# Moving the cast of the gated state to its 16-bit high half from VectorE to ScalarE

## The chip, the core and the metric

The kernel runs on 1 core of one Trainium2 chip. The metric is the device time of one execution in microseconds (us). The engines are TensorE (PE, with its weight loads as PEld), VectorE (DVE), ScalarE (ACT), GpSimd (POOL) and SyncE (SP), which issues the transfers.

## What is computed

A batch of 64 graphs of 128 nodes with 256 features passes four layers, each followed by a residual sum and a layer norm. The first layer is a gated recurrent unit over the graph, three passes long; the change lies in it:

```
for _ in range(3):
    a_in  = einsum('nm,bmd->bnd', in_mat, h)
    a_out = einsum('nm,bmd->bnd', out_mat, h)
    av = concat([a_in, a_out], -1)
    z  = sigmoid(lin(av, w3) + lin(h, u3))
    r  = sigmoid(lin(av, w4) + lin(h, u3))
    hv = tanh(lin(av, w5) + lin(r * h, u5))
    h  = (1 - z) * h + z * hv
```

The other three layers are a normalized linear attention ("lin" below), a masked softmax attention of 8 heads ("att") and a graph attention with an additive score ("end"). Their details matter here only through the order in which the engines serve them.

## The kernel before, in words

The 64 graphs are cut into 16 groups of 4, so that a tile is 128 partitions by 512 columns. A matrix product takes both factors as two 16-bit halves: a high half (`_hi`, the value rounded to 16 bits) and a low half (`_lo`, what the rounding lost), and adds three products in PSUM (`mm3`, lines 517 to 519). So each operand that is computed on the chip costs one instruction for the high half and one for the low half.

The groups run as a pipeline of four layers. One body of the program serves four groups at once: the recurrent unit of group g+3, "lin" of g+2, "att" of g+1 and "end" of g. Bodies -2 and -1 fill the pipeline; a hardware loop runs 12 full bodies, one more full body follows without the load of a next group (so 13 bodies hold both "gru" and "end" steps), and three bodies drain. In a body every engine runs 99 steps in an order of its own, written out by hand: the strings in `MERGE` name for each engine which layer's next step comes next. There are no queues between the steps on an engine: an instruction that waits for a semaphore holds up all that stands behind it on that engine.

The steps of a pass of the recurrent unit, and the lines that the change and the prediction touch (line numbers of the kernel before):

- `reset`: PE finishes the reset gate in PSUM (two halves c = 0, 1 of the features); ACT takes tanh of it into `t_reset` (L768).
- `gated`: DVE forms `rh = (t_reset + 1) * h` in 32 bits (L930, signal `rh_f`) and casts it to `rhTs_hi` (L933, signal `rh_hi`), for c = 0 and then c = 1. POOL subtracts, `rhTs_lo = rh - rhTs_hi` (L457, signal `rh_lo`).
- `candidate`: PE waits for both halves of `rh_lo` and multiplies `rhTs` by `UH`. ACT takes tanh into `cand` (L778), POOL subtracts h (L462).
- `blend`: DVE forms the new state `hT` (L938, L941). `nodes`: PE transposes `hT` (L616), half by half, for the next pass.

Steps of the other layers that stand near `gated`: `h3` of "end", where ACT copies a graph's projected rows from PSUM to `h3f` (L718, a helper that records many copies), four times per body (`h3` 0 to 3); `edge`, where PE waits for all four copies (signal `h3_f`) before it transposes columns of `h3f` (L698); `score` of "att", four exponentials per step on ACT (L822); `x1T` and `q1T` of "lin" and `oT` and `k2T` of "att", each a PE tile, its high half on ACT (L718) and its low half on DVE (L860).

```
if step == "edge":                       # on PE
    wait(pe, h3_f, g, GB)
```

Of the kernel before, what the change touches and what calls it, by code (L numbers as in the profile page):

```python
# [20 lines left out]
ACT = mybir.ActivationFunctionType  # L21
# [7 lines left out]
KC = D // P  # L29
# [90 lines left out]
def build(nc, x, adj, w3_w, w3_b, u3_w, u3_b, w4_w, w4_b, w5_w, w5_b, u5_w, u5_b, Wq, Wk, Wv,  # L120
          w_qkv, w_proj, b_proj, ln_gamma, ln_beta, W3l, a3l, beta3l, out):
    ctx = ExitStack()
    with ctx:
        def sb(name, shape, dt=F32):
            return ctx.enter_context(nc.sbuf_tensor(name, shape, dt))

        def hilo(name, shape):
            return sb(name + "_hi", shape, F16), sb(name + "_lo", shape, F16)

        def sig(name, per_group, step=1, base=0):  # L130
            return Signal(ctx, nc, name, per_group, step, base)
# [24 lines left out]
        aTs, rhs_ = hilo("aTs", [P, KC, T]), hilo("rhTs", [P, KC, T])  # L156
        t_reset, t_update = sb("t_reset", [P, KC, T]), sb("t_update", [P, KC, T])
        cand, rh2 = sb("cand", [P, KC, T]), sb("rh2", [P, KC, T])
# [60 lines left out]
        r_ps, r_t, rh_f, rh_hi, rh_lo = (sig(n, 6) for n in ("r_ps", "r_t", "rh_f", "rh_hi", "rh_lo"))  # L219
# [64 lines left out]
        def wait(eng, s, g, k):  # L284
            eng.wait_ge(s.sem, s.at(g, k))

        def first(g):

            return isinstance(g, int) and g == 0
# [426 lines left out]
        def _(act):  # L716
            def scaled(dst, src_, scale, done):
                act.activation(dst, src_, ACT.Copy, scale=scale).then_inc(done.sem, 1)  # L718
# [28 lines left out]
            def gru(step, it, g):  # L747
                k0 = KC * it
                if step == "next_x":
                    if not (isinstance(g, int) and g == -1):  # L750
                        wait(act, a_ps, g, KC * ITERS)
                    wait(act, x_loaded, g + 1, 1)
                    for c in range(KC):
                        cs = slice(c * P, (c + 1) * P)
                        act.activation(hNs[0][:, :, cs], x_in[:, :, cs], ACT.Copy).then_inc(hN_hi.sem, 1)
                    for c in range(KC):
                        wait(act, xT_ps, g + 1, c + 1)
                        act.activation(hTs[0][:, c, :], SA[c][:, :], ACT.Copy).then_inc(hT_hi.sem, 1)
                    for c in range(KC):
                        act.activation(xT[:, c, :], SA[c][:, :], ACT.Copy).then_inc(hT0.sem, 1)  # L760
                if step == "spread":
                    for c in range(KC):
                        wait(act, a_ps, g, k0 + c + 1)
                        scaled(aTs[0][:, c, :], SA[c][:, :], 1 / ADJ_SCALE, a_hi)
                if step == "reset":
                    for c in range(KC):
                        wait(act, r_ps, g, k0 + c + 1)
                        act.activation(t_reset[:, c, :], SG[c][:, :], ACT.Tanh, bias=gru_bias[:, 0, c:c + 1],  # L768
                                       scale=0.5 / W_SCALE).then_inc(r_t.sem, 1)
                if step == "update":  # L770
                    for c in range(KC):
                        wait(act, z_ps, g, k0 + c + 1)
                        act.activation(t_update[:, c, :], SG[c][:, :], ACT.Tanh, bias=gru_bias[:, 1, c:c + 1],  # L773
                                       scale=0.5 / W_SCALE).then_inc(z_t.sem, 1)
                if step == "candidate":
                    for c in range(KC):
                        wait(act, c_ps, g, k0 + c + 1)
                        act.activation(cand[:, c, :], SA[c][:, :], ACT.Tanh, bias=gru_bias[:, 2, c:c + 1],  # L778
                                       scale=1 / W_SCALE).then_inc(c_t.sem, 1)
                if step == "state" and it + 1 < ITERS:  # L780
                    for c in range(KC):
                        wait(act, h_new, g, k0 + c + 1)
                        act.activation(hTs[0][:, c, :], hT[:, c, :], ACT.Copy).then_inc(hT_hi.sem, 1)  # L783
                if step == "nodes" and it + 1 < ITERS:
                    for c in range(KC):
                        wait(act, hN_ps, g, k0 + c + 1)
                        act.activation(hNs[0][:, :, c * P:(c + 1) * P], SA[c][:, :].rearrange("p (b d) -> p b d", b=GB),
                                       ACT.Copy).then_inc(hN_hi.sem, 1)

            def layers(step, k, g):  # L790
# [56 lines left out]
                elif step == "elu":  # L847
# [3 lines left out]
                    act.activation(e3[:, :, :], m3[:, :, :], ACT.Exp).then_inc(e3_f.sem, 1)  # L851

            run_all(act, "act", gru, layers, gnn_weights, rest_weight)


        @block.vector
        def _(dve):
            def low(dst, src_, scale, hi, done):

                dve.scalar_tensor_tensor(out=dst, in0=src_, scalar=scale, in1=hi, op0=ALU.mult, op1=ALU.subtract)\  # L860
                    .then_inc(done.sem, 1)
# [56 lines left out]
            def gru(step, it, g):  # L918
                k0 = KC * it
                h = xT if it == 0 else hT  # L920
                if step == "spread":
                    for c in range(KC):
                        wait(dve, a_hi, g, k0 + c + 1)
                        low(aTs[1][:, c, :], SA[c][:, :], 1 / ADJ_SCALE, aTs[0][:, c, :], a_lo)
                if step == "gated":
                    if it == 0 and not first(g):
                        wait(dve, ln_lin["ln_out"], g - 1, GB)
                    for c in range(KC):
                        wait(dve, r_t, g, k0 + c + 1)
                        dve.scalar_tensor_tensor(out=rh2[:, c, :], in0=t_reset[:, c, :], scalar=1.0, in1=h[:, c, :],  # L930
                                                 op0=ALU.add, op1=ALU.mult).then_inc(rh_f.sem, 1)
                        wait(dve, rh_f, g, k0 + c + 1)
                        dve.tensor_copy(rhs_[0][:, c, :], rh2[:, c, :]).then_inc(rh_hi.sem, 1)  # L933
                if step == "blend":
                    for c in range(KC):
                        wait(dve, d_f, g, k0 + c + 1)
                        wait(dve, z_t, g, k0 + c + 1)
                        dve.scalar_tensor_tensor(out=diff[:, c, :], in0=t_update[:, c, :], scalar=1.0,  # L938
                                                 in1=diff[:, c, :], op0=ALU.add, op1=ALU.mult).then_inc(u_f.sem, 1)
                        wait(dve, u_f, g, k0 + c + 1)  # L940
                        dve.scalar_tensor_tensor(out=hT[:, c, :], in0=diff[:, c, :], scalar=0.5, in1=h[:, c, :],  # L941
                                                 op0=ALU.mult, op1=ALU.add).then_inc(h_new.sem, 1)
                if step == "nodes":
                    for c in range(KC):
                        cs = slice(c * P, (c + 1) * P)
                        t = SA[c][:, :].rearrange("p (b d) -> p b d", b=GB)
                        if it + 1 < ITERS:
                            wait(dve, hN_hi, g, k0 + KC + c + 1)
                            dve.tensor_tensor(hNs[1][:, :, cs], t, hNs[0][:, :, cs], ALU.subtract)\
                                .then_inc(hN_lo.sem, 1)  # L950
                        else:
                            wait(dve, x_kept, g, 1)
                            wait(dve, hN_ps, g, k0 + c + 1)
                            dve.tensor_tensor(gru_out[:, :, cs], t, x_keep[:, :, cs], ALU.add).then_inc(y0.sem, 1)  # L954
# [4 lines left out]
            def layers(step, k, g):  # L959
# [138 lines left out]
                elif step == "elu":  # L1098
# [5 lines left out]
                                             op0=ALU.add, op1=ALU.add).then_inc(y3_f.sem, 1)  # L1104

            run_all(dve, "dve", gru, layers, gnn_weights, rest_weight)


# [23 lines left out]
```

## Time and profile before

| | |
|---|---|
| median of 3 runs | 1706.05 us (1702.96 to 1707.72) |
| the profiled execution, its own time | 1706.61 us |
| its span, first to last instruction | 1704.8 us |
| mean granted TensorE clock | 0.924 |
| DMA, mean over the span | 33 GB/s |

The span is what the trace covers; the other 1.81 us of the execution lie around it. Engines overlap, so their busy times do not add up. A wait on an engine that is not the one which sets the pace at that place costs nothing, and the pace is set by different engines in different stretches of a body. Busy time of PE counts matmuls as they are modelled, so that it can be full while the array runs at its lower clock.

### The profile page before, as it was taken

What the parts mean: (1) busy time and instruction counts of PE and PEld (TensorE: products, weight loads), DVE (VectorE), ACT (ScalarE), POOL (GpSimd) and SP (SyncE); (2) the same over time, 40 slices, a digit from 0 to 9 for tenths busy, and PEclk for the clock granted to TensorE, in tenths of its full rate; (3) what the DMA queues carried; (4) which work ended last, traced back from release to release, by engine and by line L of the source; (5) the groups of instructions that cost most, each with busy time, mean ns of one, the idle gap of its engine ahead of it and who ended that gap; (6) DMA issues with size and microseconds to landing.
All of it is one profiled execution on the core that took longest, in us unless ns stands there. A gap on an engine that the chain in (4) does not pass through costs nothing. (4 is left out here: it accounts for less than half of the span.)

```text
span 1704.8 us, 31350 instructions
## 1 busy us (share of the span) xinstructions
PE 1440.6 (85%) x10657; PEld 905.5 (53%) x10657; DVE 1423.7 (84%) x2891; ACT 922.5 (54%) x2447; POOL 748.4 (44%) x535
## 2 busy tenths in 40 slices
PE   6778999899998989898999989898998989865533
PEld 3444555556565656556565656555564656544321
DVE  4555779899898989899899999898999999977663
ACT  3334565747384655647384756647483746534421
POOL 2344244464535364463536363553635353613221
PEclk9888999999999999999999999999999999977755
DMA  5000202020101102020101102020201102010100
GB/s 153 1 26 1 63 1 63 2 73 2 52 21 37 37 0 74 0 74 0 55 19 38 36 0 74 0 74 0 61 12 42 32 8 54 1 50 13 38 13 12
DMA packets 61470, 55.88 MB, mean 33 GB/s; under 512 B 8688, under 2 KB 60400, under 8 KB 61424
## 3 DMA queue, kind: packets, MB, share of 16 engines
q1 hardware_dynamic: 61424, 55.28, 11.8%
q8 instruction: 27, 0.44, 0.1%
q14 instruction: 19, 0.16, 0.0%
HBM read 21.70 MB, written 8.39 MB: 18 GB/s over the span
## 5 line engine op out<-in xcount | busy, mean ns | idle before, releaser
L457 POOL TENSOR_TENSOR rhTs_lo<-rh,rhTs_hi 128x512 f16<-128x512 f32 x96 | 129.9, 1354 | 453.2 <-DVE rhTs_hi L933 453.2
L822 ACT ACTIVATE ex<-sm,nmax 128x128 f32<-128x128 f32 x512 | 197.8, 389 | 28.3 <-DVE nmax L1037 28.2
L474 POOL TENSOR_TENSOR rstd<-vareps,half 128x4 f32<-128x4 f32 x80 | 93.3, 1167 | 137.1 <-DVE vareps L972 135.4
L616 PE MATMUL SA<-ident,hT 128*128 128x128 f32 x384 | 60.7, 289 | 70.4 <-DVE hT L941 46.2
L467 POOL TENSOR_TENSOR hTs_lo<-hT,hTs_hi 128x512 f16<-128x512 f32 x64 | 74.7, 1187 | 95.5 <-ACT hTs_hi L783 95.5
L860 DVE SCALAR_TENSOR_TENSOR pTs_lo<-ST,pTs_hi 128x512 f16<-128x512 f32 x128 | 83.5, 683 | 28.8 <-ACT pTs_hi L718 28.7
L1034 DVE TENSOR_TENSOR sm<-ST,no_edge 128x512 f32<-128x512 f32 x128 | 87.6, 684 | 23.9 <-PE ST L668 21.9
L517 PE MATMUL SG<-aTs_hi,WR_hi 128*128 128x512 f16 x192 | 78.6, 409 | 33.2 <-DVE aTs_lo L860 33.1
L517 PE MATMUL SA<-adjT_hi,hNs_hi 128*128 128x128 f16 x384 | 84.7, 250 | 21.5 <-DVE rh L954 16.9
L718 ACT ACTIVATE aTs_hi<-SA 128x512 f16<-128x512 f32 x96 | 57.3, 598 | 81.4 <-PE SA L519 79.0
L462 POOL TENSOR_TENSOR cand<-cand,hT 128x512 f32<-128x512 f32 x64 | 84.0, 1320 | 37.4 <-ACT cand L778 36.9
L938 DVE SCALAR_TENSOR_TENSOR cand<-t_update,cand 128x512 f32<-128x512 f32 x96 | 86.3, 899 | 13.3 <-POOL cand L462 13.3
L822 ACT ACTIVATION_READ_ACCUMULATOR ex<-sm,nmax 128x1 f32 x512 | 96.6, 189 | 0.0
L1037 DVE TENSOR_REDUCE nmax<-sm 128x4 f32<-128x512 f32 x128 | 87.8, 686 | 4.4
L616 PEld LDWEIGHTS SA<-ident,hT 128*128 128x128 f32 x384 | 42.1, 145 | 91.9 <-issue 61.7
L768 ACT ACTIVATE t_reset<-SG,gru_bias 128x512 f32<-128x512 f32 x96 | 63.1, 686 | 42.6 <-PE SG L519 42.4
L718 ACT ACTIVATE x2Ts_hi<-ST 128x512 f16<-128x512 f32 x64 | 36.3, 594 | 92.0 <-PE ST L639 60.5
L519 PE MATMUL SA<-adjT_hi,hNs_lo 128*128 128x128 f16 x384 | 85.7, 252 | 0.0
L518 PE MATMUL SA<-adjT_lo,hNs_hi 128*128 128x128 f16 x384 | 85.3, 251 | 0.0
L773 ACT ACTIVATE t_update<-SG,gru_bias 128x512 f32<-128x512 f32 x96 | 63.9, 684 | 34.5 <-PE SG L519 34.2
L778 ACT ACTIVATE cand<-SA,gru_bias 128x512 f32<-128x512 f32 x96 | 64.5, 692 | 29.6 <-PE SA L519 29.6
L519 PE MATMUL SG<-aTs_hi,WR_lo 128*128 128x512 f16 x192 | 79.5, 414 | 0.0
(253 smaller groups left out, 5270.9 us busy)
## 6 DMA issues: line engine op xcount, KB each, us to landing
x_in<-in_x SPq DMA_DIRECT2D x16, 512.0 KB, 5.1
x_keep<-in_x SPq DMA_DIRECT2D x16, 512.0 KB, 4.5
qst<-q2s_hi SPq DMA_DIRECT2D x128, 64.0 KB, 2.0
kst<-k2s_hi SPq DMA_DIRECT2D x128, 64.0 KB, 2.0
out_x<-y_end SPq DMA_DIRECT2D x16, 512.0 KB, 3.2
qst<-q2s_lo SPq DMA_DIRECT2D x64, 64.0 KB, 2.0
kst<-k2s_lo SPq DMA_DIRECT2D x64, 64.0 KB, 2.0
ex<-in_L_gnn_w_qkv SPq DMA_DIRECT2D x1, 768.0 KB, 6.0
```

The source lines that it names most:

```text
L457: pool.tensor_tensor(rhs_[1][:, c, :], rh2[:, c, :], rhs_[0][:, c, :], ALU.subtract)\
L462: pool.tensor_tensor(diff[:, c, :], cand[:, c, :], h[:, c, :], ALU.subtract)\
L474: pool.tensor_tensor(rstd[:, k, :], vareps[:, k, :], half[:, 0:GB], ALU.pow)\
L517: pe.matmul(dst, lhsT[0], rhs[0], start=first, stop=False, skip_group_check=again)
L518: pe.matmul(dst, lhsT[0], rhs[1], start=False, stop=False, skip_group_check=again)
L519: return pe.matmul(dst, lhsT[1], rhs[0], start=False, stop=last, skip_group_check=again)
L616: r = pe.transpose(SA[c][:, b * N:(b + 1) * N], hT[:, c, b * N:(b + 1) * N], ident[:, :])
L718: act.activation(dst, src_, ACT.Copy, scale=scale).then_inc(done.sem, 1)
L822: r = act.activation(ex[:, k % 4, j * N:(j + 1) * N], sm[:, k % 2, j * N:(j + 1) * N], ACT.Exp, bias=nmax[:, k, j:j + 1], accum_out=rsum[: ...
L938: dve.scalar_tensor_tensor(out=diff[:, c, :], in0=t_update[:, c, :], scalar=1.0, in1=diff[:, c, :], op0=ALU.add, op1=ALU.mult).then_inc(u_ ...
L1034: dve.tensor_tensor(smv, t[:, :].rearrange("p (h m) -> p h m", h=HC), mb, ALU.add)\
L1037: dve.tensor_reduce(out=nmax[:, k, :], in_=smv, op=ALU.max, axis=AX.X, negate=True)\
```

## The change

The two casts leave DVE's `gated` step. ACT, whose order already named the step `gated` but had nothing to do in it, now waits there for each half of `rh_f` and writes `rhTs_hi` by a copying activation. Nothing else changes: the same semaphores, the same buffers, and the same four `MERGE` strings.

```
@@ in ACT's gru steps, between "reset" and "update" @@
+                if step == "gated":
+                    for c in range(KC):
+                        wait(act, rh_f, g, k0 + c + 1)
+                        act.activation(rhs_[0][:, c, :], rh2[:, c, :], ACT.Copy).then_inc(rh_hi.sem, 1)
@@ in DVE's "gated" @@
                         dve.scalar_tensor_tensor(out=rh2[:, c, :], in0=t_reset[:, c, :], scalar=1.0, in1=h[:, c, :],
                                                  op0=ALU.add, op1=ALU.mult).then_inc(rh_f.sem, 1)
-                        wait(dve, rh_f, g, k0 + c + 1)
-                        dve.tensor_copy(rhs_[0][:, c, :], rh2[:, c, :]).then_inc(rh_hi.sem, 1)
```

Where the two copies come to stand decides who is behind them. In pass 1 of a full body ACT's order is, before (the four exponentials L822 are `score` 4, the `h3f` row is the copy of graph 3, the next exponentials are `score` 5):

```order
L822 ACTIVATE ex,rsum<-sm,nmax 128x128 x4
L282 REGISTER_ALU
L718 ACTIVATE h3f<-SE 128x258
L285 REGISTER_ALU
L822 ACTIVATE ex,rsum<-sm,nmax 128x128 x4
```

and after (four lines were added above, so L822 has become L826):

```order
L826 ACTIVATE ex,rsum<-sm,nmax 128x128 x4
L773 ACTIVATE rhTs_hi<-rh 128x512 x2
L282 REGISTER_ALU
L718 ACTIVATE h3f<-SE 128x258
L285 REGISTER_ALU
L826 ACTIVATE ex,rsum<-sm,nmax 128x128 x4
```

The copies stand ahead of the last `h3f` copy and of `score` 5. On DVE the same place of pass 1 reads before (the last `nmax` belongs to `score` 5):

```order
L1037 TENSOR_REDUCE nmax<-sm 128x4
L930 SCALAR_TENSOR_TENSOR rh<-t_reset,hT 128x512
L933 CAST rhTs_hi<-rh 128x512
L930 SCALAR_TENSOR_TENSOR rh<-t_reset,hT 128x512
L933 CAST rhTs_hi<-rh 128x512
L285 ISA
L1072 CAST h3s_hi<-h3f 128x1024
```

and after:

```order
L1039 TENSOR_REDUCE nmax<-sm 128x4
L934 SCALAR_TENSOR_TENSOR rh<-t_reset,hT 128x512 x2
L285 ISA
L1074 CAST h3s_hi<-h3f 128x1024
```

The two products now follow each other directly. In pass 0 the copies stand on ACT behind the second `k2T` copy and ahead of the second `x1T` copy:

```order
L718 ACTIVATE k2s_hi<-ST 128x512
L773 ACTIVATE rhTs_hi<-rh 128x512 x2
L282 REGISTER_ALU
L718 ACTIVATE x1Ts_hi<-SL 128x512
L777 ACTIVATE t_update<-SG,gru_bias 128x512 x2
```

Before, only a register instruction stood between that `k2s_hi` and `x1Ts_hi`. In pass 2 the copies stand directly behind the two tanh of the reset gate and ahead of the first `oT` copy. PE's, POOL's and SP's rows are the same in both.

## Rows read from the trace of the kernel before

**Rows 1.** The page, busy time and share of the span by engine.

```profile
PE 1440.6 (85%) x10657; PEld 905.5 (53%) x10657; DVE 1423.7 (84%) x2891; ACT 922.5 (54%) x2447; POOL 748.4 (44%) x535
```

**Rows 2.** Stretches of one body: length, busy PE, PEld, DVE, ACT, POOL, granted clock, DMA.

```profile
847.50:940.00 92.50, 86.36 (x667) 55.36 (x666) 86.06 (x180) 56.78 (x152) 46.89 (x33) 0.96 0.13 34
...
1035.50:1131.00 95.50, 86.98 (x666) 55.00 (x664) 87.80 (x180) 56.89 (x152) 46.54 (x33) 0.96 0.12 33
```

**Rows 3.** Waits, PE's longest: us in total, times, longest.

```profile
PE SA L616 <- DVE hT L941: 46.2, 53, 3.3
```

**Rows 4.** By tile and line: duration in ns, shortest, median, longest; first, last.

```profile
L933 DVE CAST rhTs_hi<-rh x96: 426/428/1267, 33.2 to 1479.7; 128x512 f16<-128x512 f32 x96
...
L783 ACT ACTIVATE hTs_hi<-hT x64: 621/628/635, 44.5 to 1464.5; 128x512 f16<-128x512 f32 x64
```

**Rows 5.** Timeline, pass 1 of one body: start, us, engine, line, what.

```profile
781.88 0.69 DVE L1037 TENSOR_REDUCE nmax<-sm 128x4 f32<-128x512 f32 x1
782.48 0.68 DVE L930 SCALAR_TENSOR_TENSOR rh<-t_reset,hT 128x512 f32<-128x512 f32 x1
783.20 0.43 DVE L933 CAST rhTs_hi<-rh 128x512 f16<-128x512 f32 x1
...
792.83 0.69 DVE L1034 TENSOR_TENSOR sm<-ST,no_edge 128x512 f32<-128x512 f32 x1 [0.88 <-PE ST L668]
...
782.75 0.18 ACT L822 ACTIVATION_READ_ACCUMULATOR ex<-sm,nmax 128x1 f32 x1
782.84 0.36 ACT L718 ACTIVATE h3f<-SE 128x258 f32<-128x258 f32 x1
...
783.34 0.62 PE L698 MATMUL SE<-ident,h3f 128*128 128x128 f32 x4
...
789.81 0.38 PE L517 MATMUL SA<-rhTs_hi,UH_hi 128*128 128x512 f16 x1
...
785.61 1.54 POOL L457 TENSOR_TENSOR rhTs_lo<-rh,rhTs_hi 128x512 f16<-128x512 f32 x1 [0.36 <-DVE rhTs_hi L933]
```

**Rows 6.** Timeline, pass 0 of the same body.

```profile
752.35 0.60 ACT L718 ACTIVATE x1Ts_hi<-SL 128x512 f16<-128x512 f32 x1 [1.14 <-PE SL L639]
752.85 0.59 ACT L718 ACTIVATE k2s_hi<-ST 128x512 f16<-128x512 f32 x1
756.69 0.60 ACT L718 ACTIVATE x1Ts_hi<-SL 128x512 f16<-128x512 f32 x1 [3.25 <-PE SL L639]
...
760.57 0.60 ACT L718 ACTIVATE q1s_hi<-SL 128x512 f16<-128x512 f32 x1 [0.48 <-PE SL L519]
...
754.98 1.16 POOL L457 TENSOR_TENSOR rhTs_lo<-rh,rhTs_hi 128x512 f16<-128x512 f32 x1 [0.36 <-DVE rhTs_hi L933]
...
756.49 0.38 PE L517 MATMUL SA<-rhTs_hi,UH_hi 128*128 128x512 f16 x1
...
761.54 0.67 DVE L860 SCALAR_TENSOR_TENSOR q1s_lo<-SL,q1s_hi 128x512 f16<-128x512 f32 x1
...
765.01 0.63 PE L616 MATMUL SA<-ident,hT 128*128 128x128 f32 x4 [0.70 <-DVE hT L941]
```

**Rows 7.** Timeline, pass 2 of the same body.

```profile
814.36 0.69 ACT L768 ACTIVATE t_reset<-SG,gru_bias 128x512 f32<-128x512 f32 x1 [1.19 <-PE SG L519]
...
817.82 0.60 ACT L718 ACTIVATE x2Ts_hi<-ST 128x512 f16<-128x512 f32 x1 [2.29 <-PE ST L682]
...
818.45 0.69 DVE L860 SCALAR_TENSOR_TENSOR x2Ts_lo<-ST,x2Ts_hi 128x512 f16<-128x512 f32 x1 [1.05 <-ACT x2Ts_hi L718]
...
820.21 0.38 PE L517 MATMUL SA<-rhTs_hi,UH_hi 128*128 128x512 f16 x1
```

**Rows 8.** Short stretches of the same body, columns as in rows 2.

```profile
796.50:799.10 2.60, 1.11 (x8) 0.83 (x8) 2.56 (x5) 2.60 (x9) 0.06 (x1) 1.00 0.00 0
807.30:809.90 2.60, 0.05 (x2) 0.04 (x2) 2.60 (x4) 0.00 (x0) 1.03 (x1) 1.00 0.00 0
810.10:813.50 3.40, 3.40 (x9) 1.18 (x8) 2.21 (x4) 1.74 (x2) 0.00 (x0) 0.50 0.00 0
```

## Prediction

> **What bounds the kernel now.** I read first the page's busy times, then the stretches by body, then PE's waits, and last the timelines of the three `gated` places in one body. The busy times name two candidates: PE and VectorE are both busy for about 85% of the span, ScalarE for 54% [rows 1]. So ScalarE looks like the right place for more work. But a share is a mean over stages, and the question is who waits for whom at the three places where a cast stands. The stretches by body show that neither engine fills a body: of 95.5 us PE is busy for 86.98 and VectorE for 87.80 [rows 2]. Some 8 us of each are waits on other engines, so a body is a chain that changes hands. PE's longest wait is for the new state `hT` from VectorE, 46.2 us in 53 waits [rows 3]: there VectorE sets the pace. Between those places PE does.
>
> **What is removed and added.** 96 casts leave VectorE. One takes 0.43 us in the median and up to 1.27 [rows 4]; 96 times the median is 41 us at least, off an engine that is busy for 1423.7. 96 copies come to ScalarE. Its nearest row is the same kind of copy from a 32-bit tile in SBUF to a 16-bit one, `hTs_hi` from `hT`: 0.63 us, 64 times within 0.014 us of each other [rows 4]. That is 60 us on ScalarE, which has room. What counts is where each copy stands.
>
> **Pass 1: a wait that was not there.** ScalarE's exponentials of `score` 4 end at 782.93, and the last `h3f` copy follows at 782.84 (neighbours overlap a little) and ends at 783.20; PE transposes it from 783.34 [rows 5]. PE had only just finished its transposes, so this copy came with 0.14 us to spare. Now the two `rhTs_hi` copies stand ahead of it, and VectorE makes the first `rh` from 782.48 to 783.16 [rows 5], after ScalarE is free. I follow it step by step. First copy: 783.20 (VectorE's own cast started 0.04 after `rh` ended [rows 5], and I take the same handover) to 783.83. Second `rh`: it no longer waits for a cast; independent instructions follow each other on VectorE 0.60 apart (781.88 to 782.48 [rows 5]), so 783.08 to 783.77. Second copy: 783.81 to 784.44. The `h3f` copy starts 0.5 after that (the copies at 752.35 and 752.85 show that step [rows 6]; with the longer copy 0.53), at 784.34, and ends at 784.70 instead of 783.20. With a handover of 0.04 PE starts its transposes at 784.74 instead of 783.34: **1.40 us later**.
>
> Nothing hides this. PE works without a wait of note from there to the scores of step 7, and VectorE waits 0.88 us for that tile at 792.83 [rows 5]; so the delay goes through PE to VectorE, which then works without a stop to the end of pass 1. The time that VectorE wins is spent waiting: for `h3f`, then for the high halves `pTs_hi`, which slide on ScalarE by the same 1.5 us. That `rhTs_lo` comes earlier helps nobody: it ended at 787.15, and PE wanted it at 789.81 [rows 5].
>
> **Pass 0: a small gain.** Here ScalarE is busy with `x1Ts_hi` and `k2s_hi` until 753.44 and then idle for 3.25 us [rows 6], so both copies fit into idle time: 753.35 to 753.98 and, 0.53 later, 753.88 to 754.51. GpSimd's two subtractions of 1.16 us then run from about 754.06 and 755.30 and end at 756.46; before, the second ended at 756.14 and PE started on the candidate at 756.49 [rows 6]. It just fits here; I allow 0.1 us for bodies with less slack. VectorE gets free about 1.6 us earlier, but soon meets others: the second `x1Ts_hi` is not there before 757.29, and `q1s_hi` not before 761.17, while VectorE reached `q1s_lo` at 761.54 [rows 6]. So of the 1.6 us some 0.3 arrive at `hT`, for whose second half PE waits 0.70 us [rows 6]. I take **0.2 us earlier**; the bounds are 0.25 later (the candidate waits) and 0.70 earlier (PE's whole wait).
>
> **Pass 2: nothing.** ScalarE's second tanh ends at 815.05. The copies follow, the second at about 816.4, and then the first `x2Ts_hi`; but the second `x2Ts_hi` comes from PE at 817.82 as before, VectorE waits for it (1.05 us), and PE wants `rhTs_lo` only at 820.21 [rows 7].
>
> **The rule against it.** The rows say that a ScalarE copy is half again as long as an undisturbed cast, 0.63 to 0.43 us, and shorter than the longest, 1.27 [rows 4]. The Trainium skill (ScalarE: Activation LUTs, Rules for kernel authors) wants cheap elementwise work on VectorE, up to about three times as fast for 16-bit data. By that factor a copy would take 1.28 us and the wait of pass 1 would grow by two times 0.65; the sum below would be 1739. The row is for the same shape and types, so I keep it.
>
> **The sum.** 13 bodies hold "gru" and "end" steps, so the wait of pass 1 comes 13 times. One body: 1.40 - 0.20 = 1.2 us. 13 times 1.2 is 16. The 9 `gated` steps of the first three groups have no `h3f` behind them; I put them at nothing, with bounds of half a microsecond each way, 4.5 in all. From the profiled execution's own 1706.6 us this gives **1722 us**. The median of the runs, 1706.05, is 0.6 below that execution, so the same sum holds for it within the rounding.
>
> **Rivals.**
> - *The lower clock follows the new wait.* In one body PE stands nearly still from 807.30 to 809.90, and then works at a granted clock of 0.50, which is 1.2 GHz, for 3.4 us [rows 8]. A new wait of 1.3 us, with transposes on both sides, could do the same. For it: PE is busy right after, so the loss, half of 3.4 us, would fall on the path. Against it: at 796.50 PE was idle for 1.5 of 2.6 us, between transposes too, and the clock stayed at 1.00 [rows 8]. Price: 1.7 times 13 is 22 more, 1744. The Trainium skill (TensorE: Matmul & The Clock Gate, HAM oscillation) says that a wait that returns in every trip of a loop can send the clock down every time; by that rule it would be this rival. The trace agrees for the wait at 807.30 and not for the one at 796.50.
> - *Faster: the clock falls elsewhere.* One body took 92.50 us, 3.0 less than its neighbour [rows 2], with no copy moved: in it PE's long wait late in the body was missing. If the shift in pass 1 brings bodies into this mode, each wins 3.0 and loses 1.2. The balance turns where more than 1.2/3.0, five of the 13, are in it; all of them give 1706.6 - 13 x 1.8 = 1683. For it: the mode exists. Against it: one body of twelve, and nothing in the change aims at that wait.
> - *Faster: VectorE sets the pace of the whole body.* Then all its time counts, at least the 41 us: 1666 or less. For it: 84% busy, and PE's longest wait. Against it: only pass 0 casts lie on VectorE's part of the chain, and there `q1s_hi` stops the gain.
> - *No difference.* If PE's work behind the transposes had slack after all, pass 1 costs nothing and pass 0 gives 13 x 0.2 = 2.6: 1704. Against it stands VectorE's wait for the scores [rows 5].
>
> **How the numbers follow.** What a measurement of this kernel can tell from no change is about 0.3%, 5 us. The forecast has 0.62, the low clock at the new wait 0.14, no difference 0.10, the other clock mode 0.10, VectorE's pace 0.04. Slower: 0.62 and 0.14, less 0.02 for a forecast that ends inside 5 us, 0.74; same: 0.10 and 0.02, 0.12; faster: 0.14. Range: the bounds of pass 0 give 13 x (-0.50 to +0.45), the early groups 4.5 each way, so the forecast alone spans 1711 to 1733. Downward it reaches to the case of no difference and a part of the other mode, 1706; upward to nearly all bodies with the low clock, 1742.
>
> **What would show it.** `rhTs_hi` should be an ACT row of 0.63 us, 96 times, and VectorE's busy time lower by 41 to 70 us. In pass 1 PE's transposes of `h3f` (L698, with new line number) should wait 1.2 to 1.4 us for ScalarE in 13 bodies, a wait that is not there before; a body should be about 1.2 us longer. In pass 0 PE's wait for the second `hT` should shrink from 0.70 to about 0.4, and in pass 2 nothing should move. The forecast is wrong if those transposes start without a wait, if bodies get shorter, or if a granted clock of 0.50 stands right behind them.

## The result, and the profile after

The changed kernel takes **1713.77 us** in the median of 20 runs (1711.43 to 1717.61). The kernel before, on the same chip, takes 1706.05 in 20 runs (1696.60 to 1712.89). The ratio is 1.0052, 95% interval 1.0038 to 1.0066: slower by 7.7 us, where 16 were forecast. The profiled execution took 1713.42 us, its span is 1711.6 at a mean granted clock of 0.925.

The page's busy times, to be read against [rows 1]:

```profile
PE 1434.4 (84%) x10657; PEld 905.0 (53%) x10657; DVE 1342.1 (78%) x2795; ACT 975.7 (57%) x2543; POOL 731.7 (43%) x535
```

VectorE lost 96 instructions and 81.6 us, more than the 41 to 70 that the prediction gave as a sign; ScalarE gained 96 and 53.2. The new row is what the prediction took it for. By tile and line (duration in ns, shortest, median, longest):

```profile
L773 ACT ACTIVATE rhTs_hi<-rh x96: 618/630/632, 33.8 to 1485.0; 128x512 f16<-128x512 f32 x96
```

PE's longest waits (us in total, times, longest), against [rows 3]:

```profile
PE SG L517 <- DVE aTs_lo L864: 38.7, 28, 2.5
PE SA L616 <- DVE hT L943: 35.5, 40, 3.3
...
PE SE L698 <- ACT h3f L718: 18.6, 14, 1.5
```

The third line is the forecast wait: 13 of its 14 waits stand in the bodies, 1.38 us in twelve and 1.45 in the last, and PE does not wait there in the kernel before. (The fourteenth, 0.57 us, stands in a draining body of both kernels.) The second line lost 10.7 us and 13 of its 53 waits: one wait per body went away. Pass 1 of the same body as in [rows 5], in the timeline of the changed kernel:

```profile
783.66 1.23 ACT L773 ACTIVATE rhTs_hi<-rh 128x512 f16<-128x512 f32 x2 [0.27 <-DVE rh L934]
784.79 0.37 ACT L718 ACTIVATE h3f<-SE 128x258 f32<-128x258 f32 x1
...
785.30 0.62 PE L698 MATMUL SE<-ident,h3f 128*128 128x128 f32 x4 [1.38 <-ACT h3f L718]
...
794.53 2.50 POOL L462 TENSOR_TENSOR cand<-cand,hT 128x512 f32<-128x512 f32 x2
...
797.02 0.68 DVE L940 SCALAR_TENSOR_TENSOR cand<-t_update,cand 128x512 f32<-128x512 f32 x1
```

and the end of the same pass in the kernel before:

```profile
793.36 2.50 POOL L462 TENSOR_TENSOR cand<-cand,hT 128x512 f32<-128x512 f32 x2
...
795.06 1.36 DVE L938 SCALAR_TENSOR_TENSOR cand<-t_update,cand 128x512 f32<-128x512 f32 x1
796.45 0.69 DVE L941 SCALAR_TENSOR_TENSOR hT<-cand,hT 128x512 f32<-128x512 f32 x1
...
797.28 0.63 PE L616 MATMUL SA<-ident,hT 128*128 128x128 f32 x4 [0.79 <-DVE hT L941]
```

The wait of 1.38 is there. What follows it was not foreseen. Before, VectorE's `cand` stood beside GpSimd's (793.36 to 795.86) and took 1.36 us, and PE waited 0.79 for the state behind it. After, VectorE's starts 1.96 us later by the trace and GpSimd's only 1.17: GpSimd is nearly done (797.03) when VectorE gets there, the instruction takes 0.68, and PE's wait is gone.

Whole stretches of two neighbouring bodies (columns as in [rows 2]):

```profile
735.80:831.40 95.60, 86.33 (x665) 55.08 (x665) 82.61 (x174) 60.18 (x158) 45.67 (x34) 0.96 0.12 33
831.40:927.00 95.60, 86.36 (x665) 55.08 (x666) 82.61 (x174) 60.17 (x158) 45.68 (x34) 0.96 0.12 33
```

Such a body is no longer than a "long" body of the kernel before, one of those of 95.4 to 95.8 us. To see where the time went I took the starts of PE's first matmul of each step in the 12 bodies of the loop. The table holds the mean length of the stretches in one body, for all kernels of this study; the stretches left out have nearly the same length everywhere (12.42, 6.46, 7.97, and 2.28 to 2.41). The kernels were measured on several chips, so a ratio is always to the kernel before on the same chip. "Pass 0" runs from the spread products to the transposes of `hT` that end the pass; "to h3f" from the reset products of pass 1 to the transposes of `h3f`; "to nodes 1" from the candidate products of pass 1 to the transposes of `hT`; "to reset 2" from there to the reset products of pass 2; "to cand 2" from there to its candidate products.

| kernel | median us | ratio to before, 95% | pass 0 | to h3f | to nodes 1 | to reset 2 | to cand 2 | body |
|---|---|---|---|---|---|---|---|---|
| before | 1706.05 | | 28.88 | 7.23 | 7.47 | 12.45 | 9.92 | 95.14 |
| **changed** | 1713.77 | 1.0052 [1.0038, 1.0066] | 28.21 | 8.73 | 6.80 | 12.59 | 9.95 | 95.44 |
| e1 before, filled | 1709.67 | 1.0053 [1.0034, 1.0073] | 29.62 | 7.23 | 7.46 | 12.73 | 8.65 | 94.88 |
| e2 changed, filled | 1696.88 | 0.9972 [0.9955, 0.9989] | 27.91 | 8.74 | 6.80 | 12.60 | 8.65 | 93.86 |
| e3 passes 0 and 2 only | 1699.41 | 0.9995 [0.9974, 1.0016] | 28.33 | 7.23 | 7.46 | 12.45 | 9.92 | 94.52 |
| e4 pass 1 only | 1780.52 | 1.0463 [1.0433, 1.0493] | 33.89 | 8.73 | 6.80 | 12.59 | 9.92 | 101.08 |
| e5 `h3f` first | 1690.88 | 0.9923 [0.9892, 0.9954] | 28.39 | 7.23 | 7.91 | 11.57 | 8.93 | 93.19 |
| e6 behind `probT` | 1714.53 | 1.0054 [1.0034, 1.0074] | 28.37 | 7.23 | 7.86 | 12.57 | 10.26 | 95.44 |
| e7 e6, filled | 1691.84 | 0.9932 [0.9902, 0.9961] | 27.91 | 7.23 | 7.86 | 12.57 | 8.65 | 93.39 |
| e8 wait alone | 1722.30 | 1.0112 [1.0080, 1.0145] | 29.19 | 9.19 | 6.80 | 12.59 | 9.29 | 96.24 |
| e9 before, apart | 1678.59 | 0.9854 [0.9828, 0.9880] | 29.67 | 7.23 | 7.46 | 10.64 | 8.65 | 92.92 |
| e10 changed, apart | 1670.08 | 0.9804 [0.9778, 0.9830] | 28.17 | 8.74 | 6.80 | 10.50 | 8.65 | 92.04 |
| e11 e6, apart | 1664.29 | 0.9768 [0.9743, 0.9794] | 28.31 | 7.23 | 7.86 | 10.47 | 8.65 | 91.70 |
| e12 e3, apart | 1665.37 | 0.9785 [0.9743, 0.9827] | 28.47 | 7.23 | 7.47 | 10.89 | 8.65 | 91.88 |

The stretches come from one profiled execution each. That of e5 took 1683.52 us, the least of its runs, so its bodies are shorter than is usual for it.

Over the 13 bodies the changed kernel's trace against that of before gives: to `h3f` +19.5 us, to nodes 1 -8.7, pass 0 -8.3, to reset 2 and candidate 2 +3.3, the rest -0.4, in all +5.3; another 1.5 lies ahead of the first of these bodies and behind the last. That is the 6.8 us between the spans.

Some of this is no work of the moved casts but of the granted clock. In eleven of the 12 bodies of the loop both kernels have a low stretch, one at a granted clock of 0.50, on the spread products of pass 0; on the reset products of pass 2 the kernel before has one in nine, the changed kernel in all twelve. But in the changed kernel they lie a little earlier against PE's work. Short stretches of the changed kernel, the first right behind the new wait, the second on the reset products of pass 2:

```profile
785.30:788.70 3.40, 3.40 (x18) 1.83 (x19) 2.26 (x4) 3.38 (x14) 1.78 (x2) 1.00 0.00 0
810.40:813.80 3.40, 2.65 (x7) 1.00 (x8) 2.08 (x6) 1.06 (x1) 0.00 (x0) 0.50 0.00 0
```

Behind the new wait the clock stayed at 1.00. In the second stretch it is 0.50, and PE is busy for 2.65 of 3.40 us where it was busy for all 3.40 before [rows 8]: the first part now falls on PE's own wait. Half of the 0.75 us is 0.38, and the stretch to candidate 2 is 9.95 where it is 10.34 in the long bodies of before.

### The profile page after: what moved, and what is told of

Same layout as the page of the kernel before. It is cut to its first block and busy times, and to the rows that moved or that the text cites. A ratio compares the mean times of both kernels' runs of the same rounds, so it can differ in the third digit from the quotient of the medians.

```text
span 1711.6 us, 31350 instructions
## 1 busy us (share of the span) xinstructions
PE 1434.4 (84%) x10657; PEld 905.0 (53%) x10657; DVE 1342.1 (78%) x2795; ACT 975.7 (57%) x2543; POOL 731.7 (43%) x535
## 5 line engine op out<-in xcount | busy, mean ns | idle before, releaser
L457 POOL TENSOR_TENSOR rhTs_lo<-rh,rhTs_hi 128x512 f16<-128x512 f32 x96 | 114.8, 1216 | 456.0 <-ACT rhTs_hi L773 456.0
L826 ACT ACTIVATE ex<-sm,nmax 128x128 f32<-128x128 f32 x512 | 197.7, 389 | 28.9 <-DVE nmax L1039 28.9
L826 ACT ACTIVATION_READ_ACCUMULATOR ex<-sm,nmax 128x1 f32 x512 | 96.5, 189 | 0.0
L940 DVE SCALAR_TENSOR_TENSOR cand<-t_update,cand 128x512 f32<-128x512 f32 x96 | 82.6, 861 | 14.0 <-POOL cand L462 13.9
L518 PE MATMUL SG<-aTs_lo,WR_hi 128*128 128x512 f16 x192 | 78.9, 411 | 0.0
```

Source lines behind the costliest of these rows:

```text
L457: pool.tensor_tensor(rhs_[1][:, c, :], rh2[:, c, :], rhs_[0][:, c, :], ALU.subtract)\
L518: pe.matmul(dst, lhsT[0], rhs[1], start=False, stop=False, skip_group_check=again)
L826: r = act.activation(ex[:, k % 4, j * N:(j + 1) * N], sm[:, k % 2, j * N:(j + 1) * N], ACT.Exp, bias=nmax[:, k, j:j + 1], accum_out=rsum[: ...
```

## Experiments

**The path: which pass carries what.** e3 and e4 make the change in passes 0 and 2, or in pass 1 alone. The cut is against the changed kernel.

```diff
@@ e3, on ACT and on DVE (e4: (1,) in place of (0, 2)) @@
-                if step == "gated":
+                if step == "gated" and it in (0, 2):
...
+                        if it not in (0, 2):
+                            wait(dve, rh_f, g, k0 + c + 1)
+                            dve.tensor_copy(rhs_[0][:, c, :], rh2[:, c, :]).then_inc(rh_hi.sem, 1)
```

> The change in passes 0 and 2 alone; in pass 1 the casts stay on VectorE. Theory 'path' and the forecast: PE's transposes of h3f have no wait, pass 0 gives 0.2 to 0.3 per body, so 1702 to 1704 if the clock falls as in the kernel before. Theory 'clock': where the low stretches fall decides, and the time can be anything from 1695 to 1712 with bodies of unlike length. A loss of 8 us as in the changed kernel would mean that pass 1 is not the cause.

> The change in pass 1 alone. Theory 'path': 1.5 - 0.67 = 0.83 per body, 11 us slower than the kernel before, 1717, and 2 to 4 slower than the whole change. The forecast: 1.4 per body, 18 us, 1724. Theory 'clock': the body stays at 95.57 us as in the changed kernel, because a later PE meets less of the low stretch, 1714 like the whole change.

e3 is even with the kernel before (0.9974 to 1.0016); its time is below the 1702 to 1704 of the path, as is that of the kernel before on this chip, 1701.30. The wait at `h3f` is gone, the win in pass 0 stays, and a long body of it still has both low stretches. So there is no loss without the copies of pass 1. e4, at 1780, lies outside all that was expected and is no answer. To `h3f` and to nodes 1 it reads as the changed kernel, but it loses 5 us a body in a place that the edit doesn't touch, at the head of the loop on VectorE:

```profile
766.76 0.69 DVE L864 SCALAR_TENSOR_TENSOR aTs_lo<-SA,aTs_hi 128x512 f16<-128x512 f32 x1 [1.82 <-issue]
770.53 0.69 DVE L864 SCALAR_TENSOR_TENSOR aTs_lo<-SA,aTs_hi 128x512 f16<-128x512 f32 x1 [3.08 <-issue]
```

"issue" is idle time with nothing to wait for. The page's table of queues counts, for e4,

```profile
q14 instruction: 74, 0.61, 0.1%
```

and for the changed kernel

```profile
q14 instruction: 19, 0.16, 0.0%
```

In eleven of e4's 12 bodies four of these packets fall into the first 12 us. So VectorE waits while instructions are loaded, in e4 alone, though its program is shorter than before's. Why the loop is loaded anew there is open.

e8 asks the question of e4 in another way: the kernel before keeps all its casts, and ScalarE makes two more copies in pass 1, ahead of `h3f`, into a tile that nothing reads.

```diff
+                if step == "gated" and it == 1:
+                    for c in range(KC):
+                        wait(act, rh_f, g, k0 + c + 1)
+                        act.activation(spare[:, c, :], rh2[:, c, :], ACT.Copy)
```

> The kernel before, with two copies of the gated state added on ScalarE in pass 1, ahead of the h3f copy, into a tile that nothing reads; VectorE keeps all its casts. It measures the new wait by itself, without a change to VectorE's instructions. Theory of the path: 1.50 us more up to the transposes behind h3f, 0.67 of it back at the nodes of pass 1, so 0.8 a body; with the kernel before's mixed clock about 10 to 15 us over it, 1713 to 1720. Prediction's step as it stood (nothing hides the 1.40 us): 18 us or more, over 1720. Rival, that the wait hides the second fall of the clock in every body and costs nothing: within 4 us of the kernel before.

1722.30 against 1703.65 for the kernel before on that chip, 18.6 more. The stretch to `h3f` grew by 1.96, not 1.50, because the second `rh` still stands behind the first cast on VectorE. PE's line:

```profile
PE SE L699 <- ACT h3f L719: 24.5, 14, 1.9
```

Again 0.67 comes back at nodes 1, with VectorE's casts in place: what gives it back is the delay itself, not the time that VectorE won. 13 times the difference of 1.96 and 0.67 is 16.8. The time lies where the expectation put the prediction's step as it stood, that nothing hides the wait; but the stretches show a longer wait of which a third is given back. So the new wait, as a mechanism, is real and costs time by itself.

e5 and e6 take the wait away inside the changed kernel, by moving the two copies of pass 1 in ScalarE's order behind the last `h3f` copy, or further, behind `probT` 3 ("g" is a step of the recurrent unit, "a" one of "att", "e" one of "end"; ACT's first string is shown, and the two letters that it loses at its end stand ahead of the second).

```diff
-    "act": "gaagaeagellalagegelgaeglagelggelgagaeaaaaaelgeagegaaaaelgegeleaaalaagglegalagaegggalgalgag"
+    "act": "gaagaeagellalagegelgaeglagelggelgagaeaaaaaelgeaeggaaaaelgegeleaaalaagglegalagaegggalgalg"      # e5
+    "act": "gaagaeagellalagegelgaeglagelggelgagaeaaaaaelgeaeaaaggaelgegeleaaalaagglegalagaegggalgalg"      # e6
```

> The changed kernel with one difference in ScalarE's order: in pass 1 the two copies of the gated state stand behind the last copy of h3f instead of ahead of it. Theory of the path (the changed kernel's wait of 1.38 us at PE's h3f transposes is the cost): that wait is gone, and the stretch from the reset products of pass 1 to the transposes behind h3f takes 7.23 us again as in the kernel before. But the exponentials and high halves of score 5 still stand behind the copies, about 0.45 us later than in the kernel before, so part of the win comes back further on: I expect some 0.4 us less a body, 5 us in all, 1704 to 1710. Rival, that the wait at the transposes is the whole cost and nothing further down the order matters: 1.4 us less a body, 18 us in all, 1693 to 1698. Rival, that the clock alone sets the difference of the two kernels: within 3 us of the changed kernel.

> The changed kernel with the two copies of pass 1 moved further back in ScalarE's order, behind the exponentials of score 5 and the copies of their transposes, where ScalarE has idle time. Theory of the path: no wait at the h3f transposes (7.23 us for that stretch, as before) and nothing later in pass 1 (7.46 us from candidate to nodes, as before), while passes 0 and 2 keep what the change gave: the time of the kernel that makes the change in passes 0 and 2 only, 1699 to 1703. Rival, that VectorE's time won in pass 1 is worth something by itself: under 1697. Rival, that the late high halves of the gated state hold up the candidate products: the stretch from the transposes to the candidate of pass 1 grows over 6.46 us, and the time is above 1706.

Both missed, in opposite directions. In pass 1 the two are alike: 7.23 to `h3f`, and 7.91 and 7.86 to nodes 1. By these stretches both should be 0.4 us a body faster than the changed kernel. e5 is 24 us faster than e6 on the same chip, and e6 is no faster than the changed kernel (1.0054 to 1.0052 of the kernel before). All of the difference lies behind nodes 1: 11.57 and 8.93 against 12.57 and 10.26. e6's time would fit its last rival, but that rival's sign is missing: from the transposes to the candidate of pass 1 it takes 6.46 us as everywhere. So something at the reset of pass 2 weighs more than anything the change moved.

**The clock held.** In e1 (kernel before), e2 (changed) and e7 (e6), PE multiplies a constant weight in three long waits; the results are not used.

```diff
+            def fill(n):
+                for _ in range(n):
+                    pe.matmul(SL[0][:, :], WR[0][:, 0, 0:P], WR[0][:, :, :].rearrange("p k d -> p (k d)"),
+                              start=True, stop=True)
...
+                if not first(g) and step == "reset" and it == ITERS - 1:
+                    wait(pe, n2_f, g - 1, GB)
+                    fill(11)
+                if not first(g) and step == "nodes" and it == ITERS - 1:
+                    fill(7)
+                if not first(g) and step == "spread" and it == 0:
+                    fill(5)
```

> The kernel before, with extra matmuls on PE of one constant weight tile into the PSUM bank of 'lin', which is free there: 11 ahead of the reset gate of pass 2, 7 ahead of the node transposes of pass 2, 5 ahead of the first spread of a group. They compute nothing that is used; they fill PE's longest waits so that its clock need not fall. If low-clock stretches cost PE work on the path (theory 'clock'), both stretches of a body vanish, the granted clock is 1.00 in a body and each body is up to 1.7 + 1.6 us shorter: 13 x 3.3 = 43 us, about 1664. If the low clock falls where others hold the pace, the time stays within 5 us of 1706.

> The changed kernel with the same extra matmuls. Against the kernel before with them the clock is out of the comparison. Theory 'path' (pass 1 costs PE 1.5 us at the transposes of h3f, the node transposes of pass 1 give back 0.67 since VectorE is no longer late there, pass 0 gives back 0.2 to 0.3): 0.5 to 0.65 per body, 7 to 8 us slower than that kernel. Theory of the forecast (1.2 per body, nothing given back in pass 1): 16 us slower. Theory 'clock alone' (without the clock the two kernels are alike): within 3 us.

> The kernel with the copies of pass 1 further back, and in PE's three long waits matmuls of a constant weight whose results nothing uses, so that PE doesn't stand still there. With the clock held, pass 0 is paced by VectorE, and there the casts that left it count in full: bodies of about 93.1 us by the rows of the filled changed kernel (93.95) less 1.50 at the h3f transposes plus 0.67 at the nodes of pass 1. 13 bodies of 0.83 less than the filled changed kernel's 1697: 1684 to 1689. Rival, that filler costs as much as it gives here: 1697 to 1702, as without it.

The low stretches are gone from these places, and the kernel before does not get faster. The filler has a price of its own there: in two bodies of e1, in which nothing else holds PE up ahead of reset 2, the 11 matmuls do, for 2.4 us. The changed kernel does get faster: e2 is 13 us under e1, where its expectation had it slower or even by each of three theories, and e7 is 23 under e6 (its expectation was 1684 to 1689, so 3 us were missing). The place is pass 0: 29.62 in e1, 27.91 in e2. 0.4 of these 1.7 us stand ahead of the candidate products, the greater part behind them. With PE early there, VectorE sets the pace, and what makes it late is seen in its timeline beside GpSimd's, in e1

```profile
756.23 3.28 DVE L994 TENSOR_SCALAR x<-y_end,meanvar,rstd 128x256 f32<-128x256 f32 x4
...
756.70 2.67 POOL L462 TENSOR_TENSOR cand<-cand,xT 128x512 f32<-128x512 f32 x2 [0.51 <-ACT cand L790]
```

and in e2

```profile
755.74 1.37 DVE L996 TENSOR_SCALAR x<-y_end,meanvar,rstd 128x256 f32<-128x256 f32 x4
...
757.40 2.50 POOL L462 TENSOR_TENSOR cand<-cand,xT 128x512 f32<-128x512 f32 x2 [2.00 <-ACT cand L794]
```

The same four instructions take 3.28 us where GpSimd's `cand` runs beside them, 1.37 where it starts after them. Without the two casts VectorE is through before GpSimd starts. In the kernel before, with its low stretch in pass 0, they took 2.34, and that pass was shorter than with the clock held.

**The collision at the reset of pass 2.** The same pattern stands there. Timeline of the kernel before, a long body and the body of 92.5 us of [rows 2]:

```profile
804.84 3.77 DVE L1016 SCALAR_TENSOR_TENSOR y<-u,rstd,x 128x256 f32<-128x256 f32 x4
...
805.79 2.54 POOL L505 TENSOR_TENSOR base<-base,x 128x1024 f32<-128x1024 f32 x1 [0.98 <-ACT base L849]
...
901.19 1.67 DVE L1016 SCALAR_TENSOR_TENSOR y<-u,rstd,x 128x256 f32<-128x256 f32 x4
...
902.75 2.36 POOL L505 TENSOR_TENSOR base<-base,x 128x1024 f32<-128x1024 f32 x1 [1.59 <-ACT base L849]
```

Behind `y` stands `aTs_lo`, for which PE waits ahead of the reset products. Where `base` starts 0.95 us after `y`, `y` takes 3.77, PE stands still for 2.6 us and the granted clock is 0.50 behind that wait [rows 8]. Where it starts 1.56 after, `y` takes 1.67 and neither happens; that body is 3 us shorter. In it PE was slow somewhat earlier, right behind the nodes of pass 1 (a short stretch of the kernel before):

```profile
895.40:898.80 3.40, 3.40 (x37) 2.56 (x36) 3.00 (x10) 1.96 (x4) 1.63 (x2) 0.50 0.00 0
```

Counted from nodes 1, `base` starts 1.25 us later there than in the long body and `y` only 0.64, and so the two missed each other. The groups by line tell how often they meet (busy us and mean ns of 64 `y`; about 27 is no meeting at all). The kernel before, two bodies of 13 without:

```profile
L1016 DVE SCALAR_TENSOR_TENSOR y<-u,rstd,x 128x256 f32<-128x256 f32 x64 | 51.9, 872 | 1.1 <-POOL rstd L492 1.1
```

The changed kernel, where they meet in all 13:

```profile
L1018 DVE SCALAR_TENSOR_TENSOR y<-u,rstd,x 128x256 f32<-128x256 f32 x64 | 56.0, 937 | 1.1 <-POOL rstd L492 1.1
```

And e5, where they meet in four; e6 has the changed kernel's number, 56.1:

```profile
L1018 DVE SCALAR_TENSOR_TENSOR y<-u,rstd,x 128x256 f32<-128x256 f32 x64 | 37.2, 643 | 1.1 <-POOL rstd L492 1.1
```

In none of the kernels of this study does a body without a meeting have the second fall of the clock: its stretch to candidate 2 is 8.65. A meeting is not always enough for it: in two bodies of the kernel before, and in eight of e8's, `y` takes 3.77 and the next stretch is 8.65 all the same.

e9 to e12 keep the two apart by one wait on GpSimd; e9 is the kernel before with it, e10 the changed kernel, e11 e6 and e12 e3.

```diff
                 if step == "elu":
+                    if not (isinstance(g, int) and g >= NG - 2):
+                        wait(pool, y1_f, g + 2, GB)
                     wait(pool, relu_f, g, 1)
```

> The kernel before, with one wait added on GpSimd: its addition into base (L505) starts only when VectorE's four y instructions (L1018) of the same trip are done. In the rows these four take 3.76 us where base runs beside them and 1.67 where it does not, and PE then waits 2.5 us for aTs_lo ahead of the reset products of pass 2. Theory of the collision (it makes the long wait, and the wait makes the second fall of the clock): y 1.67 us in every body, the stretch from the nodes of pass 1 to the reset of pass 2 11.1 us as in the one body of the kernel before that took 92.68, no granted clock of 0.50 on the reset products, the next stretch 8.65; nine of twelve bodies win 3 us, 1672 to 1680. Rival, that GpSimd's base then comes late and VectorE waits for it: the win stays under 10 us. Rival, that the clock falls for another reason at that place: y 1.67, but the low stretch and 10.34 stay, 1688 to 1693.

> The changed kernel with the same wait on GpSimd. With it the second fall of the clock should be gone in both kernels, so that the difference to the kernel before with that wait is the path of the change alone: 1.50 more at the h3f transposes, 0.67 less at the nodes of pass 1, 0.2 to 0.3 less in pass 0, about 0.6 a body. Theory of the path: 6 to 10 us slower than the kernel before with the wait, 1679 to 1688. Rival, that the change's whole cost is where it puts the falls of the clock: within 3 us of it. Rival, that VectorE's time counts once the waits are gone: faster than it by over 3 us.

> The kernel with the copies of pass 1 further back in ScalarE's order, with the same wait on GpSimd. By the rows so far: 7.23 us at the h3f transposes, 7.86 at the nodes of pass 1, 11.1 ahead of the reset of pass 2 and 8.65 behind it, passes 0 as in the changed kernel. Against the changed kernel with the wait that is 1.50 less and 1.06 more, 0.4 a body: some 5 us faster than it, and within 4 us of the kernel before with the wait. Rival, that the order of the copies in pass 1 no longer matters: the same as the changed kernel with the wait, within 3 us.

> The kernel with the change in passes 0 and 2 only, with the wait on GpSimd that keeps base apart from y; in pass 1 the casts stay on VectorE. Theory of the path: pass 0 as in the kernel with the copies of pass 1 further back (27.9 us from the spread products to the nodes of pass 0 with the clock held, 28.6 with a fall), 7.23 at the h3f transposes and 7.46 instead of 7.86 at the nodes of pass 1: 0.4 a body less than that kernel, 5 us, 1657 to 1661, about 20 us under the kernel before with the wait; then the change wins in pass 0 and loses in pass 1. Rival, that moving the casts of pass 1 also helps: as that kernel or slower, 1663 to 1668.

Read e9's line of `y` against those above:

```profile
L1018 DVE SCALAR_TENSOR_TENSOR y<-u,rstd,x 128x256 f32<-128x256 f32 x64 | 26.8, 480 | 1.1 <-POOL rstd L492 1.1
```

Four take 1.67 us in every body, the stretch to reset 2 is 10.64, no low stretch on the reset products, and the kernel is 1.5% faster than before. The theory of the collision holds, and the time lies in its range. Then the sign of the change turns: e10 is 8.5 us **faster** than e9, where 6 to 10 us slower were expected and a win was the third rival. The stretches name the place. To `h3f` +1.50 and to nodes 1 -0.67 stand as ever; but pass 0 is 1.50 shorter (28.17 against 29.67). e9's bodies without the fall in pass 0 have the same `x` of 3.28 us as e1. PE's wait for `h3f` is still in e10:

```profile
PE SE L700 <- ACT h3f L720: 18.6, 14, 1.5
```

e11 takes it away and wins another 5.8 us, as expected (that it would be within 4 us of e9 was not borne out: it is 14 under it): 1664.29, the fastest kernel of the study, 2.3% under the kernel before. e12, on another chip, has 0.4 us a body less than e11 at nodes 1 and is no faster; 1665.37 is in its rival's range and not in that of the path. In seven of its bodies the stretch to reset 2 is 11.18 instead of 10.48, with a granted clock of 0.50 behind nodes 1. There the clock took back what the path gave: 4.9 us of some 5.

## Why the sign was right and the size was not

- **Pass 1, the wait: right.** ScalarE's copy is 0.63 us; the forecast wait of 1.2 to 1.4 measured 1.38 in the bodies, and the copy of `h3f` stands where the working put it (784.79 against 784.34, in a body that lies 0.47 later in its trace at the reset of pass 1). e8 shows that it costs by itself, e5 and e11 that it goes when the order is mended.
- **"Nothing hides this": the step that failed.** The prediction followed the delay through PE to VectorE, "which then works without a stop to the end of pass 1", and took over VectorE's durations as they stood. One of them was not its own: `cand`, 1.36 us beside GpSimd, is 0.68 alone. The delay moved VectorE further than GpSimd, out of the collision. 0.67 of the 1.50 us came back at the transposes of `hT`, so the term was 0.83 a body in place of 1.40.
- **Pass 0: right in sign, mis-sized.** 0.2 us a body was forecast, 0.64 came (8.3 over 13), inside the bounds of -0.25 and 0.70. 0.42 of it lies between the candidate products and nodes 0, where VectorE is earlier: this part took 7.18 to 7.37 us in eleven bodies of before and 8.45 in two, and takes 7.01 in all of the changed kernel's. There the four `x` meet GpSimd no more (in the body of [rows 6], and in the changed kernel's):

```profile
758.67 2.34 DVE L982 TENSOR_SCALAR x<-y_end,meanvar,rstd 128x256 f32<-128x256 f32 x4
...
758.58 1.37 DVE L984 TENSOR_SCALAR x<-y_end,meanvar,rstd 128x256 f32<-128x256 f32 x4
```

  The rest is the low stretch that lies further inside PE's wait. It did not show where the forecast looked: PE's wait for the second `hT` is 0.70 as before. With the clock held, or with `y` and `base` apart, the casts are worth 1.5 to 1.7 us there (e1 to e2, e9 to e10), and that is beyond the upper bound: in most bodies of before `x` takes 2.34, so its collision with GpSimd, 3.28 in full, stands there in part only.
- **Pass 2: nothing by itself, as forecast,** but the stretches behind nodes 1 lost 3.3 us in the sum over the bodies: 4.1 in the two in which `y` and `base` now meet and did not before, 2.6 in two in which they had met without a second fall of the clock, and a gain of 3.4 in the nine long ones, where the low stretch lies earlier. The three terms as measured, 0.83 - 0.64 + 0.25 = 0.44 us a body, are 5.7 in 13 bodies; with the rest of -0.4 and the 1.5 outside they are the 6.8 between the spans.
- **The rivals.** *The lower clock follows the new wait*: no, 1.00 behind it. The Trainium skill (TensorE: Matmul & The Clock Gate, HAM oscillation) made this the likelier by its rule; the wait returns in every body here and the clock did not fall at it. *The clock falls elsewhere*: the mode's price was read rightly (3.0 us a body), and its cause was not looked for. Such a body is short because `y` and `base` miss each other in it, and the change went the other way, from two bodies of that kind to none. *VectorE sets the pace of the whole body*: VectorE lost 81.6 us of busy time and the kernel got slower; but in pass 0 its time does count, as e10 shows. *No difference*: no, the interval of the ratio is clear of 1; the mean body of the loop, 0.30 us longer, comes near it, for reasons other than slack behind the transposes.
- **The rule against it.** By the factor of three in the Trainium skill (ScalarE: Activation LUTs, Rules for kernel authors) the copy would have been 1.28 us, an estimate; all 96 rows are 0.62 to 0.63.

So the wait is the largest term of what makes the kernel slower, as forecast, but two things that the working took as fixed, durations on VectorE beside GpSimd and where the clock falls, moved the time by amounts of the same order. The sign was partly luck: pass 1 and pass 0 alone leave 0.19 us a body, 2.5 us, less than a measurement can tell from nothing; the 3.3 behind nodes 1 and the 1.5 outside the bodies stood in no term of the sum, and with `y` and `base` apart the same change is a gain of 8.5 us.

What stays open: why each order settles into its own pattern of low stretches (e5 and e6 have nearly the same path up to nodes 1), why e4 loads instructions anew, the 1.5 us outside the 13 bodies, and most of the 8.4 us by which e1 lies above the kernel before on its chip: their two traces are 1.0 us apart.

## What to carry to other kernels

Before you take over a duration from a trace, look at what ran beside it: on VectorE the same instruction may be half as long once GpSimd is done, so a delay can pay part of itself back and a freed slot can be worth more than its own time. When a single change moves 1% of the time, list the lengths of all bodies first: bodies of different length mean that something else is deciding, and here one wait on GpSimd was worth over three times what the change cost. Put a new copy on an engine behind whatever others wait for, not where the old one stood in another engine's order.

## What the runs showed of the hardware

- **VectorE beside GpSimd.** Four `y` take 1.67 us or 3.77, four `x` 1.37 or 3.28, one `cand` 0.68 or 1.36, one cast 0.43 or 1.27. Of the 96 casts of the kernel before, the 34 that overlap an instruction of GpSimd take 1.26 to 1.27, the other 62 take 0.43. The 64 `y` of the changed kernel by tile and line (ns: shortest, median, longest):

```profile
L1018 DVE SCALAR_TENSOR_TENSOR y<-u,rstd,x x64: 472/480/2572, 151.7 to 1567.2; 128x256 f32<-128x256 f32 x64
```

The median keeps its 480 and the longest is 2572: of four, one waits and the others run as ever. The Trainium skill (SBUF — State Buffer, SBUF: two separate sides) calls the port that the two engines share an exclusive lock, which a VectorE operation with two inputs in SBUF also needs against a GpSimd operation that reads SBUF; the trace agrees. e9, which moves only GpSimd's start, shows the price: 2.1 us a body on VectorE, and 27 us in the kernel, with the falls of the clock behind it.
- **Holding the clock up may win nothing.** The kernel before with filler (e1: mean clock 0.947 against 0.924) was 0.5% slower than without. In its trace the stretch to candidate 2 is 1.27 us shorter, but pass 0 is 0.74 longer, where VectorE sets the pace. In the changed kernel the same filler was worth 0.8% (0.9972 against 1.0052 of the kernel before).
- **A shorter program can load more.** e4's program for VectorE is shorter by 32 instructions in the trace than the kernel before, and it waits for instructions at the head of the loop for 5 us a body.
